# Four-layer sandwich kernel: three normalisations moved from VectorE to ScalarE, one affine step reordered

## The chip, the cores and the metric

One Trainium2 chip, one of its cores. The metric is the device time of one launch in microseconds; the median of three launches is given. A profiled launch gives the trace, in which PE is TensorE, PEld its weight loads, DVE is VectorE, ACT is ScalarE, POOL is GpSimd and SP is SyncE, which issues all DMAs here.

## What is computed

Eight sequences of 1024 tokens with 256 features go through four layers. Each layer is `x = x + LN(f(LN(x)))`, with f in turn: attention across the 16 heads of the same token (scores are 16 x 16 per token, over features of a head), a mixture of 16 experts with shared experts, a bidirectional Mamba block, and a ternary ("bit") feed-forward net with `relu(h)^2`.

```python
def _layernorm(x, axis=-1, eps=1e-05):
    m = jnp.mean(x, axis=axis, keepdims=True)
    v = jnp.var(x, axis=axis, keepdims=True)
    return (x - m) / jnp.sqrt(v + eps)
...
    x = x + _layernorm(_L0_attn_ref(_layernorm(x, axis=-1), ...
    x = x + _layernorm(_L0_ffn_ref(_layernorm(x, axis=-1), ...
    x = x + _layernorm(_L1_attn_ref(_layernorm(x, axis=-1), ...   # Mamba; its own result is also normalised, * ln_w + ln_b
    x = x + _layernorm(_L1_ffn_ref(_layernorm(x, axis=-1), ...
```

All of it is float32.

## The kernel before

A sequence is 8 tiles of 128 tokens; tiles 0 to 3 are chunk 0 and tiles 4 to 7 chunk 1. The attention of the first sequence runs alone in a phase of its own. Then there is one phase per sequence (`for seq in range(NSEQ)`), which holds the experts, the Mamba scan (8 units of 16 states) and, last, the **merged stretch**: the attention of the next sequence, tile by tile, interleaved with the closing of the Mamba layer of chunk 0 and the whole feed-forward net of this sequence. `then` says that there is a next sequence; in the eighth and last phase it is false and the stretch has no attention. All five engines run queues written out by hand; each engine takes its own in order, and semaphores tie them. An engine-wide barrier ends a phase.

Attention of tile i in the merged stretch (functions inside `attention`): ScalarE copies the transposed tile (`x_evac`, L669), PE projects (`project_qk`, L607 and L608; `project_v`, L615 and L616), ScalarE spreads q and v (`spread_q`, L676; `spread_v`, L683), VectorE multiplies q and k (`products`, L718, one instruction of 4096 elements per partition), GpSimd adds a quarter of them up (`pre_add`, L795), PE sums them by 24 matmuls with the identity (`scores`, L627), VectorE takes the maximum of the softmax and subtracts it (`maxima`, L729 and L734), ScalarE takes the exponential (`exps`, L689), GpSimd multiplies with v (`probs`, L538, 4096 elements per partition), and VectorE sums and divides (`outputs`, L750, L738, L760, L764). For the last tile `probs` is shared half and half by GpSimd and VectorE. Both have the same line, L538.

Closing of a layer for a chunk: `ln_stats` on VectorE (L423, L426), `ln_rstd` on GpSimd (L434, L436), the application on VectorE: `ln_apply` (L445: four instructions, one per tile, subtract the mean and multiply by 1/std), or with weight and bias of the Mamba norm `ln_affine` (L453, four, and L459, four), then `add_residual` on GpSimd (L469, four). Chunk 0 of the Mamba layer has three normalisations in a row: "stats0", "rstd0", "apply0" (affine), "stats1", "rstd1", "apply1", "add", "stats2", "rstd2", "apply2"; the last one feeds the transposes of chunk 0 (`xn_tensor`, L479), its copies (`xn_scalar`, L488) and the second half of the feed-forward net. The feed-forward net runs `up` (L1685, with `relu` L1911 and `square` L1920 on ScalarE) and `bit_down` (L1699, with `bit_out`, L1924) for chunk 1 first, then for chunk 0; its own closing is `f_close`.

The order around the change: VectorE runs per tile i `products(i+1)`, `maxima(i)`, `outputs(i-1)`, then what `CLOSE_LAST` names for i; GpSimd runs `pre_add(i+1)`, `probs(i)`, then what `CLOSE_LAST_POOL` names; ScalarE runs `x_evac(i+2)`, `exps(i)`, `spread_v(i+1)`, the `relu` and `bit_out` of i, `spread_q(i+2)`; PE runs `scores(i)`, `transposed(i+2)`, the `up` and `bit_down` of i, `project_qk(i+2)`, `project_v(i+2)`. Elsewhere in the kernel, in the experts' closing, ScalarE already normalises by scale and bias (`apply_close`, L1802).

## Time and profile before

| | us |
|---|---|
| median of 3 launches (lowest to highest) | 6700.57 (6697.25 to 6719.73) |
| the profiled launch, its own time | 6701.15 |
| the profiled launch, span of the trace | 6699.2 |
| seven merged stretches of about 139 us each | 975 |
| the last stretch, without attention | about 76 |

The page of the profile gives each engine's busy share of the whole span. It mixes phases with different limits, so the stretch that the change touches has to be read by itself: its busy times by engine, then what each engine waits for in it, and then the timeline of each engine.

### The profile page before, as it was taken

The numbers are of one execution on the slowest core, as the hardware profiler recorded it, in microseconds if no ns is written. First come the engines' busy times: TensorE is split into PE (matmuls) and PEld (weight loads), VectorE is DVE, ScalarE is ACT, GpSimd is POOL, SyncE is SP. The second block draws the span as 40 slices with busy tenths as digits, with TensorE's granted clock in tenths as the row PEclk, the third lists the DMA queues.
The fourth block names the chain that finished last, engine by engine and source line by source line (L and its number), as shares of the span: only waits on it lengthen the run. The fifth ranks groups of instructions, "written<-read, shape, count | busy, mean of one in ns | idle before, by whom it ended". The sixth has DMA issues, their size and how long they took to land. (4 is left out here: it accounts for less than half of the span.)

```text
span 6699.2 us, 57713 instructions
## 1 busy us (share of the span) xinstructions
PE 5622.2 (84%) x17964; PEld 3210.5 (48%) x17964; DVE 5465.3 (82%) x6032; ACT 3129.1 (47%) x6598; POOL 4306.0 (64%) x2590
## 2 busy tenths in 40 slices
PE   5788888787988879878789887898878888788887
PEld 3444455443644436444365444554445544455444
DVE  5579985899858998489984999849998599975996
ACT  1157621666216662166522775227642377423773
POOL 3268861789517885188760996619865299643984
PEclk8899999999999999999999999899999999999999
DMA  2101111111111111011110111101111011110110
GB/s 79 45 32 48 42 33 50 37 47 48 29 45 42 45 53 35 36 39 46 53 44 23 45 48 51 54 7 48 46 50 54 13 48 48 42 47 20 48 45 32
DMA packets 252054, 284.56 MB, mean 42 GB/s; under 512 B 144954, under 2 KB 209378, under 8 KB 245860
## 3 DMA queue, kind: packets, MB, share of 16 engines
q1 hardware_dynamic: 251748, 280.88, 13.0%
q8 instruction: 143, 2.34, 0.1%
q14 instruction: 163, 1.34, 0.1%
HBM read 259.76 MB, written 21.07 MB: 42 GB/s over the span
## 5 line engine op out<-in xcount | busy, mean ns | idle before, releaser
L2057 POOL TENSOR_TENSOR wk<-wk 128x1024 f32<-128x1024 f32 x1024 | 2382.8, 2360 | 22.7 <-DVE wk L1377 14.0
L1367 DVE TENSOR_TENSOR_SCAN wk<-ps,wk 128x1024 f32<-128x1024 f32 x1024 | 2311.6, 2275 | 91.5 <-ACT ps L1897 59.1
L1589 PE MATMUL ps<-wk,ident 128*128 128x512 f32 x4096 | 2033.4, 624 | 24.1 <-DVE wk L1387 24.1
L1897 ACT ACTIVATE ps<-wk,Aneg 128x255 f32<-128x255 f32 x4096 | 1701.8, 462 | 717.2 <-DVE wk L1367 705.9
L1589 PEld LDWEIGHTS ps<-wk,ident 128*128 128x128 f32 x4096 | 750.0, 200 | 653.2 <-issue 612.5
L1377 DVE TENSOR_TENSOR wk<-wk,ps 128x1024 f32<-128x1024 f32 x800 | 955.2, 1194 | 11.0 <-issue 10.9
L434 POOL TENSOR_SCALAR rstd<-mv 128x4 f32<-128x4 f32 x128 | 30.9, 242 | 1100.7 <-DVE mv L426 1100.7
L1584 PE MATMUL ps<-wk,sel 112*128 112x256 bf16 x800 | 230.1, 288 | 491.0 <-DVE wk L1377 480.7
L1532 PE MATMUL ps<-xnp,inT 128*128 128x256 f32 (+1 forms) x2048 | 561.3, 400 | 82.0 <-ACT wk L1775 62.7
L1532 PEld LDWEIGHTS ps<-xnp,inT 128*128 128x128 f32 x2048 | 397.6, 199 | 329.3 <-issue 117.3
L538 POOL TENSOR_TENSOR wk<-wk 128x4096 f32<-128x4096 f32 x64 | 529.5, 8273 | 24.2 <-ACT wk L689 23.9
L1993 POOL TENSOR_TENSOR wk<-wk 128x1024 f32<-128x1024 f32 x224 | 521.3, 2360 | 3.2
L1222 DVE TENSOR_TENSOR wk<-wk,ps 128x512 f32<-128x512 f32 x192 | 131.7, 686 | 434.6 <-PE ps L1635 433.6
L1584 PEld LDWEIGHTS ps<-wk,sel 112*128 112x128 bf16 x800 | 77.7, 97 | 815.6 <-DVE wk L1377 767.1
L1350 DVE SCALAR_TENSOR_TENSOR wk<-ps,convw,wk 128x256 f32<-128x256 f32 x768 | 370.0, 482 | 69.6 <-ACT wk L1809 49.6
L1629 PE MATMUL ps<-xnp,wk 128*128 128x512 f32 x768 | 398.0, 642 | 21.1 <-PEq L71 21.1
L795 POOL TENSOR_TENSOR wk<-wk 128x1024 f32<-128x1024 f32 x64 | 150.8, 2356 | 356.7 <-DVE wk L718 356.7
L1635 PE MATMUL ps<-xnp,wk 128*128 128x512 f32 x768 | 371.3, 606 | 0.0
L627 PE MATMUL ps<-wk,ident 128*128 128x256 f32 x1536 | 364.8, 396 | 3.0 <-DVE wk L734 1.6
L1865 ACT ACTIVATE wk<-ps 128x512 f32<-128x512 f32 x192 | 114.7, 597 | 528.0 <-PE ps L1629 528.0
L1495 PE MATMUL ps<-wk 128*128 128x256 f32 x1536 | 346.1, 382 | 0.0
L1809 ACT ACTIVATE wk<-ps,convb,convw 128x256 f32<-128x256 f32 x224 | 126.5, 565 | 440.8 <-PE ps L1532 440.8
(188 smaller groups left out, 7723.9 us busy)
## 6 DMA issues: line engine op xcount, KB each, us to landing
wk<-bc_scr SPq DMA_DIRECT2D x312, 512.0 KB, 3.6
wk<-in_wgT SPq DMA_DIRECT2D x8, 1536.0 KB, 8.1
wk<-in_wuT SPq DMA_DIRECT2D x8, 1536.0 KB, 11.2
wk<-in_wdn SPq DMA_DIRECT2D x8, 1536.0 KB, 6.9
wk<-in_x SPq DMA_DIRECT2D x16, 512.0 KB, 8.0
wk<-in_x SPq DMA_DIRECT2D x8, 1024.0 KB, 5.6
o_scr<-wk SPq DMA_DIRECT2D x64, 128.0 KB, 3.0
wk<-o_scr SPq DMA_DIRECT2D x32, 256.0 KB, 3.7
```

Of the source, the lines that this page charges most:

```text
L538: return engine.tensor_tensor(prodO[i % 2][:, heads], Es[i % 2][:, heads].rearrange("p q (a k) -> p q a k", a=1).broadcast_to([P, n, D, H] ...
L627: mm = nc.tensor.matmul(s_slot(), ident[:], prodS[i % 2][:, d, :], start=(d == order[0]), stop=(d == order[-1]))
L1350: V.scalar_tensor_tensor(out=o, in0=x[:, s:s + MC], scalar=convw[:, d, e, TAPS - 1 - j:TAPS - j], in1=o, op0=ALU.mult, op1=ALU.add)\
L1367: V.tensor_tensor_scan(h, in_time(d, flat(decay(m))), h, 0.0, ALU.mult, ALU.add).then_inc(scanned, 1)
L1377: V.tensor_tensor(hc[w % RC], hb[m % DS], col(c_row()).broadcast_to([P, NDI, MC]), ALU.mult)\
L1532: mm = nc.tensor.matmul(o, inT[:, d, k, row:row + P], xnp[:, k, x0:x0 + (XW if kind == X else MC)], start=(k == 0), stop=(k == KC - 1))
L1589: mm = nc.tensor.matmul(bank(j), ident[:], h[:, 2 * j:2 * j + 2, :] .rearrange("p e t -> p (e t)"), start=first, stop=last)
L1629: mm = nc.tensor.matmul(bank(s % 2), wgT[:, k, j * P:(j + 1) * P], xnT[:, k, c * CH:(c + 1) * CH], start=(k == 0), stop=(k == KC - 1))
L1635: mm = nc.tensor.matmul(bank(2 + s % 2), wuT[:, k, j * P:(j + 1) * P], xnT[:, k, c * CH:(c + 1) * CH], start=(k == 0), stop=(k == KC - 1))
L1897: nc.scalar.activation(decay(m)[:, e, rest(d)], dl[g % 2][:, e, rest(d)], ACT.Exp, scale=Aneg[:, d, e, n:n + 1]).then_inc(dA_done, 1)
L1993: nc.gpsimd.tensor_tensor(hb[n], hb[n], col(Bb[j % 2][:, i, :]).broadcast_to([P, NDI, MC]), ALU.mult).then_inc(pw, 1)
L2057: nc.gpsimd.tensor_tensor(hb[n], du[g % 2], col(Bb[j % 2][:, n % NB, :]) .broadcast_to([P, NDI, MC]), ALU.mult).then_inc(dbu, 1)
```

## The change

Three of the four-instruction applications of the merged stretch leave VectorE: "apply1" and "apply2" of the Mamba closing of chunk 0, and the first application of the feed-forward net's closing (chunk 1). ScalarE does them in a new function `norm_close` as `x * rstd + bias`, and GpSimd makes the bias, minus mean times rstd, in a new function `norm_bias` (two instructions on 128 x 4 elements, right behind each `ln_rstd`). ScalarE waits for the bias (`nb_made`) at the end of its turns i = 1, 4 and 6. "stats2" on VectorE moves from turn 2 to turn 3, and "rstd2" on GpSimd from turn 2 to turn 3. On VectorE, `maxima(0)` moves behind "apply0" and "stats1": the affine application now stands between `products(1)` and the first softmax maximum.

```diff
+        mbias = [area(at_bias + i * (NT // NCH), NT // NCH) for i in range(2)]
+        nbias = mbias + [area(11 * KB + KB // 2 + i * (NT // NCH), NT // NCH) for i in range(3)]
...
+            NB0 = 2
...
-            CLOSE_LAST = {1: "apply1", 2: "stats2", 3: "apply2"}
-            CLOSE_LAST_POOL = {0: "rstd1", 1: "add", 2: "rstd2"}
+            CLOSE_LAST = {3: "stats2"}
+            CLOSE_LAST_POOL = {0: "rstd1", 1: "add", 3: "rstd2"}
+            NORM_LAST = {1: 1, 4: 2}
...
                     close_step(0, "stats0", 3, 1)
                     if then:
                         products(1)
-                        maxima(0)
                     close_step(0, "apply0", 3, 1)
                     close_step(0, "stats1", 3, 1)
+                    if then:
+                        maxima(0)
                     for i in range(1, NT):
...
                         if i == 5:
                             f_close(0, "stats")
-                        if i == 6:
-                            f_close(0, "apply")
...
+                    def norm_close(cs, src, c, k):
+
+                        act.wait_ge(nb_made, 2 * (k + 1 - NB0))
+                        for i in range(CT):
+                            t = c * CT + i
+                            nc.scalar.activation(ytok[:, t, :], src[:, t, :], ACT.Identity, bias=nbias[k][:, i:i + 1],
+                                                 scale=rstd[:, t:t + 1]).then_inc(cs[4], 1)
...
                         if then and i + 2 < NT:
                             spread_q(i + 2)
+                        if i in NORM_LAST:
+                            norm_close(mcs, ytok if NORM_LAST[i] == 1 else xt, 0, 2 + NORM_LAST[i] - 1)
+                        if i == 6:
+                            norm_close(fcs, ytok, 1, 4)
...
+                    def norm_bias(cs, c, nth, k):
+
+                        pool.wait_ge(cs[2], 2 * (nth + 1))
+                        nc.gpsimd.tensor_tensor(nbias[k], mv[:, c * CT:(c + 1) * CT, 0],
+                                                rstd[:, c * CT:(c + 1) * CT], ALU.mult).then_inc(nb_made, 1)
+                        pool.wait_ge(nb_made, 2 * (k - NB0) + 1)
+                        nc.gpsimd.tensor_scalar(nbias[k], nbias[k], -1.0, None, ALU.mult).then_inc(nb_made, 1)
...
                         if i in CLOSE_LAST_POOL:
                             close_step(0, CLOSE_LAST_POOL[i], 3, 1)
+                            if CLOSE_LAST_POOL[i] != "add":
+                                level = int(CLOSE_LAST_POOL[i][-1])
+                                norm_bias(mcs, 0, 3 + level, 2 + level - 1)
                         if i == 5:
                             ln_rstd(pool, fcs, 1, 0)
+                            norm_bias(fcs, 1, 0, 4)
```

## Rows read from the trace of the kernel before

**Rows 1.** Page, part 1: busy time, share of the span and instructions per engine

```profile
PE 5622.2 (84%) x17964; PEld 3210.5 (48%) x17964; DVE 5465.3 (82%) x6032; ACT 3129.1 (47%) x6598; POOL 4306.0 (64%) x2590
```

**Rows 2.** Sums by stretch: us, then busy of PE, PEld, DVE, ACT, POOL; clock, DMA, GB/s

```profile
887.00:1026.30 139.30, 129.76 (x491) 90.09 (x489) 127.59 (x115) 31.74 (x70) 95.76 (x32) 0.98 0.11 19
...
5805.00:5944.50 139.50, 129.98 (x485) 90.39 (x484) 127.58 (x115) 31.73 (x70) 95.71 (x32) 0.96 0.11 19
6622.90:6694.60 71.70, 60.40 (x216) 39.67 (x215) 22.16 (x66) 21.91 (x42) 15.63 (x22) 0.98 0.02 8
```

**Rows 3.** Waits of PE in the first merged stretch: total, times, longest

```profile
PE ps L615 <- ACT wk L683: 6.1, 2, 3.5
PE ps L1699 <- ACT wk L1920: 2.3, 1, 2.3
```

**Rows 4.** Timeline of DVE, first merged stretch: start, us, what, count

```profile
901.35 0.42 DVE L734 TENSOR_TENSOR wk<-ps,mx 128x256 f32<-128x256 f32 x1
901.69 11.72 DVE L453 SCALAR_TENSOR_TENSOR ytok<-ytok,mv,lnw 128x256 f32<-128x256 f32 x4
...
927.08 7.08 DVE L445 TENSOR_SCALAR ytok<-ytok,mv,rstd 128x256 f32<-128x256 f32 x4
...
956.58 6.67 DVE L445 TENSOR_SCALAR ytok<-xt,mv,rstd 128x256 f32<-128x256 f32 x4
...
1002.52 6.02 DVE L445 TENSOR_SCALAR ytok<-ytok,mv,rstd 128x256 f32<-128x256 f32 x4
```

**Rows 5.** Timeline of DVE in the scan, where GpSimd is idle

```profile
798.25 1.66 DVE L453 SCALAR_TENSOR_TENSOR ytok<-ytok,mv,lnw 128x256 f32<-128x256 f32 x4
```

**Rows 6.** Timeline of POOL, first merged stretch; in brackets: idle before, and releaser

```profile
901.06 2.35 POOL L795 TENSOR_TENSOR wk<-wk 128x1024 f32<-128x1024 f32 x1 [2.95 <-DVE wk L718]
904.34 8.79 POOL L538 TENSOR_TENSOR wk<-wk 128x4096 f32<-128x4096 f32 x1 [0.93 <-ACT wk L689]
...
932.46 2.98 POOL L469 TENSOR_TENSOR xt<-xt,ytok 128x256 f32<-128x256 f32 x4 [0.23 <-DVE ytok L445]
...
949.69 0.22 POOL L434 TENSOR_SCALAR rstd<-mv 128x4 f32<-128x4 f32 x1
...
951.00 2.37 POOL L795 TENSOR_TENSOR wk<-wk 128x1024 f32<-128x1024 f32 x1
```

**Rows 7.** Timeline of ACT, first merged stretch

```profile
921.85 0.42 ACT L689 ACTIVATE wk<-wk 128x256 f32<-128x256 f32 x1 [6.97 <-DVE wk L734]
...
924.43 0.39 ACT L676 ACTIVATE wk<-ps 128x256 f32<-128x256 f32 x1
```

**Rows 8.** Timeline of PE, first merged stretch

```profile
907.53 1.13 PE L615 MATMUL ps<-wk 128*128 128x256 f32 x4
...
922.58 1.66 PE L615 MATMUL ps<-wk 128*128 128x256 f32 x4 [2.64 <-ACT wk L683]
...
924.49 6.40 PE L627 MATMUL ps<-wk,ident 128*128 128x256 f32 x24
...
958.72 5.45 PE L627 MATMUL ps<-wk,ident 128*128 128x256 f32 x24
...
1001.33 5.34 PE L627 MATMUL ps<-wk,ident 128*128 128x256 f32 x24
...
1012.37 0.92 PE L1699 MATMUL ps<-wk 128*128 128x256 f32 x3 [2.26 <-ACT wk L1920]
```

**Rows 9.** Instructions that write ytok, ACT: duration ns min/median/max, first and last start

```profile
L1802 ACT ACTIVATE ytok<-ytok,wk,rstd x32: 585/587/602, 401.6 to 6144.2; 128x256 f32<-128x256 f32 x32
```

**Rows 10.** Sums by stretch, 6.8 us behind a PE gap of 1.87 and of 2.64 us

```profile
512.90:519.70 6.80, 6.65 (x20) 3.28 (x21) 6.66 (x9) 4.26 (x9) 6.80 (x4) 1.00 0.00 0
...
922.60:929.40 6.80, 6.80 (x23) 5.11 (x24) 6.70 (x4) 2.22 (x5) 6.80 (x2) 0.75 0.15 16
```

**Rows 11.** Timeline of the last phase: ACT, then PE

```profile
6636.67 0.60 ACT L1911 ACTIVATE wk<-ps 128x512 f32<-128x512 f32 x1 [0.60 <-PE ps L1685]
...
6641.79 14.08 PE L1699 MATMUL ps<-wk 128*128 128x256 f32 x64 [1.72 <-ACT wk L1920]
```

More of the change, by code:

```diff
@@ L182, in build @@
         shift = area(at + 2 * MC + DS // 2 * NDI, NT // NCH)
+        at_bias = at + 2 * MC + DS // 2 * NDI + NT // NCH
         at = 128 * KB
@@ L1002, in build @@
                 "cm sig gated out_mm out_ev xn_mm xn_ev xe_mm xe_ev xe_nb c_part kept pw psig",
-                "sel_in wt_in h_mm relu_done sq_done f_mm f_ev x_out",
+                "sel_in wt_in nb_made h_mm relu_done sq_done f_mm f_ev x_out",
             )
@@ L1018, in build @@
                  cm, sig, gated, out_mm, out_ev, xn_mm, xn_ev, xe_mm, xe_ev, xe_nb, c_part, kept, pw, psig) = ms_
-                (sel_in, wt_in, h_mm, relu_done, sq_done, f_mm, f_ev, x_out) = fs_
+                (sel_in, wt_in, nb_made, h_mm, relu_done, sq_done, f_mm, f_ev, x_out) = fs_
                 e_added, e_xn_ready = ecs[5], ecs[7]
```

## The prediction, made before the changed kernel was run

> **What bounds the kernel now.** The page [rows 1] has PE at 84% and VectorE at 82%, so it can't say which of them a change in one stretch helps. I went to the sums by stretch: of the first merged stretch of 139.3 us (the first line; the second is the seventh stretch, the third the last phase's), PE is busy 129.8 us and VectorE 127.6 us, ScalarE only 31.7 us [rows 2]; the seven such stretches agree within 0.1 us in VectorE's busy time. That is nearly a tie, and the busy time of VectorE needs a second look, since a group's busy time counts an instruction that is held as busy. The timeline of VectorE shows it: four affine instructions L453 take 11.72 us, four L445 take 7.08, 6.67 and 6.02 us [rows 4], where the same four L453 take 1.66 us while GpSimd is idle [rows 5]. The timeline of GpSimd beside it names the cause. L453 begins at 901.69 under `pre_add` (901.06 to 903.41) and ends at 913.41, 0.28 us behind the end of `probs(0)` (904.34 + 8.79 = 913.13) [rows 4, 6]. L445 of 927.08 similarly ends with the additions L469 that follow `probs(1)`. So VectorE is held whenever one of these forms meets a GpSimd instruction on SBUF; the products L718, with one operand in PSUM, are not held beside GpSimd. The Trainium skill (SBUF — State Buffer, on the shared port pair) says that the two engines contend for one pair of ports, that it is "an exclusive lock, not a bandwidth split", and that the first to start keeps it for its instruction; the ends at 913.41 and 913.13 agree.
>
> Held time per stretch: 11.72 - 1.66 = 10.1 us for L453 and, at 4 x 0.41 = 1.6 us unheld, 5.4, 5.0 and 4.4 us for the three L445, 25 us in all. What is it worth? The waits of PE say: PE stands still 6.1 us for `spread_v` (two times, 2.64 and 3.5 us) and 2.3 us for the squares [rows 3], and nearly nowhere else. Behind the first of these gaps the granted clock is 0.75 over 6.8 us, half of that time at the lower level (1.2 GHz) [rows 10]: the four L615 take 1.66 instead of 1.13 us and the 24 matmuls of `scores` 6.40 instead of 5.45 [rows 8], 1.5 us lost. The second gap costs as much. From 942 us on, PE hardly stops. **PE therefore bounds the second half of the stretch**, VectorE and GpSimd the first, and the change can win PE's idle time, not VectorE's 25 us.
>
> **The change, step by step** (first stretch; times of its trace, new times worked out from durations).
>
> 1. *The affine step ahead of `maxima(0)`.* `products(1)` ends at 900.98, and `pre_add(1)` starts 0.08 us later on its signal [rows 6]; L453 follows `products(1)` in VectorE's own queue without a wait, so it starts ahead of it. After the first L453 (0.4 us) I let GpSimd take its turn, because L469 and L445 alternate when they meet: four L469 take 2.98 us and VectorE's L445 beside them stretch as well [rows 6]. So `pre_add(1)` ends at 903.7, the other seven affine instructions run unheld at 0.40 us each from then: 906.2. Statistics, 1.6 us: 907.85. `maxima(0)` takes 0.87 us and ends at 908.7 (before 901.35 + 0.42 = 901.77 [rows 4]), 6.9 us late. The alternative bounds: VectorE keeps its turn through all eight (2 us sooner), or is held like before (it can't be by `probs(0)`, which needs `exps(0)`, hence `maxima(0)`).
> 2. *What hangs on `exps(0)`.* It now starts at 908.8; `probs(0)` starts 4.9 us late, at 909.3 instead of 904.34 [rows 6], and ends at 918.1. ScalarE's `spread_v(1)` ends at 909.4, and `project_v(2)`, which PE has at 907.53 [rows 8], waits for it: a **new PE gap of 1.95 us**. From exp to `spread_q` there are 2.97 us in the next turn (921.85 to 924.82) [rows 7], so `spread_q(2)` ends at 911.75 and `products(2)` runs 911.8 to 916.1 (before from 916.63).
> 3. *The clock behind the new gap.* After a PE gap of 1.87 us in the scan the clock stayed at 1.00, after 2.64 us it fell to half [rows 10]. 1.95 is close to the former: I take no drop, and 1.6 us per stretch as the other bound.
> 4. *PE from there.* `project_v(2)` at 909.5, `scores(1)` 910.8 to 916.2. Then every input is early: `spread_v(2)` at 917.8 (PE needs it at 921.8), `pre_add(2)` at 922.3 (needed two thirds through `scores(2)`, 926.6), `pre_add(3)` at 936.4 (938.9), so both old gaps and both drops of the clock vanish (the second gap of 3.5 us taken to cost as much clock as the first). Gained: 2.64 + 3.5 + 2 x 1.55 = 9.2; paid: 1.95. `scores(4)` starts at 951.4 instead of 958.72 [rows 8]: **-7.3 us**.
> 5. *GpSimd.* Added: three bias pairs. `ln_rstd` takes 1.31 us (949.69 to 951.00) [rows 6]; two more small instructions are about 2 x 0.3 = 0.6 us (bounds 0.5 and 1.2, by L434 and by the second instruction of `ln_rstd`). All are covered: GpSimd ends `probs(3)` at 956.3, the moved "rstd2" with its bias at 958.2, `pre_add(5)` at 960.5, which `scores(5)` needs at 971. The "stats2" that it waits for is at 951.9. Its queue is never ahead of PE by less than 2.5 us after tile 3. If that cover went, each us of it would cost one.
> 6. *ScalarE.* Each of the twelve activations takes 0.587 us [rows 9], 0.49 apart: 2.0 us per group. First group: bias at 920.0, ScalarE comes to it at 922.3, next needed at 928.6. Second: 966.6 to 968.5, `xn_tensor` on PE at 972.9. Third: 995.5 to 997.5, `exps(7)` at 1000.5. So nothing. The Trainium skill (ScalarE: Activation LUTs, rules for kernel authors) speaks against such a move: multiplications and additions belong on VectorE, which is faster per element. Unheld that is so here, 0.41 against 0.587 us, and by the rule the change costs 2.1 us per stretch; but held, VectorE's four take 6.0 to 7.1 us, and ScalarE is busy 31.7 of 139.3 us.
> 7. *The end of the stretch.* The last held L445 (6.02 us at 1002.52) [rows 4] stood ahead of `maxima(7)`, to 1008.5. Now that follows `scores(7)`, which ended at 1001.33 + 5.34 = 1006.67 [rows 8] and moves by 7.2: 999.5. `exps(7)` 1000.5, the last two relu and squares to 1004.65, `bit_down(4)` from 1004.65 instead of 1012.37 [rows 8]: -7.7. On the other branch `probs(7)` on GpSimd ends at 1006.9; VectorE's own half of it is held till then and ends at 1009.0; before it ended at 1008.5 + 0.8 (`maxima`) + 5.3 (`outputs(6)`) + 2.3 = 1016.9: -7.9. Both branches feed the attention's output and the last closing, so the stretch ends **7.7 us earlier**. Its remainder (about 27 us to the barrier) is unchanged.
> 8. *The last phase.* No attention and no GpSimd load: nothing is held there, so the change only costs. ScalarE reaches the first group behind relu(5) (6636.67) [rows 11] and waits for the bias until 6639.5; with 2.0 us of its own the squares of up(7) end 2.35 us late, and `bit_down(0)` (6641.79, behind a gap of 1.72 us [rows 11]) sees a gap of 4.1 us, which drops the clock: +1.6. The second group stands behind `bit_out(3)` and ahead of the transposes: +1.2. The third delays the last squares: +0.5. **+5.7 us** (bounds 2 and 8).
>
> Sum: 7 x (-7.7) + 5.7 = -48.2. The profiled launch took 6701.15 us, of which 6699.2 is its span; the median of the launches is 6700.57, 0.6 us less. **Predicted 6653 us**, -0.7%.
>
> **Rivals.**
> - *A: VectorE keeps its turn through the affine step.* Then `maxima(0)` ends 2 us sooner, no PE gap arises, and each stretch gains 9.65: 6701 - 67.5 + 5.7 = **6639**. For it: VectorE starts 0.08 us ahead of `pre_add(1)` and its instructions queue without a wait. Against: L445 and L469 alternate.
> - *B: the clock falls behind the new gap* (1.95 is between 1.87 and 2.64): 6.1 per stretch, **6664**.
> - *C: VectorE's time was the bound.* All 25 us return in every stretch: 6701 - 175 + 6 = **6532**. Against: PE has only 9.5 us of idle time in the stretch [rows 2].
> - *D: slower.* ScalarE, in order, stands at a bias wait, with `x_evac` and thus PE's projections queued behind it. The first group decides from the point at which its bias is later than 926.6 (I have 920.0), the third later than 998.5 (986). For the kernel to be slower by 0.3%, the wait must reach (48 + 20) / 7 = 9.7 us past that in each stretch: **6721**. For it: the wait sits on GpSimd, behind a `probs` of 8.8 us; one more such instruction in front would do it. Against: slack of 6.6 and 12 us.
> - *E: the change doesn't do what it says*: the holds only move, to another VectorE form or because `pre_add` and `probs` close up, and half the gain goes: 6701 - 27 + 6 = **6680**.
>
> **How the numbers follow.** Forecast (within 6 us) 0.48, A 0.14, B 0.2, C 0.03, D 0.04, E 0.11. The likeliest case gives 6653. The range takes in A with 3 us for the last phase and B with the upper bound of the last phase and some clock elsewhere: 6636 to 6674, leaving out C, D and E, 0.18. Faster by over 0.3% (20 us, below 6680.5; about what a measurement of this kernel can tell from no change) holds for the forecast, A, B, C and half of E: 0.9. Slower by over 0.3% is D, 0.04; the rest, 0.06, is within.
>
> **What the profile would show.** L453 four in about 4.5 us, followed by `maxima(0)` ending near 908.7 on the old clock; no L445 between the first and last `outputs`; VectorE's busy time in the stretch down to about 103 us and new VectorE waits for PE; a PE gap near 2 us at L615 at 907.5, and none at the second and third L615 of before; stretches of 131.6 us; the last phase about 6 us longer, with a PE gap of 4 us ahead of L1699. Wrong if PE has gaps behind L469, L795 or the new ScalarE instructions, or if the clock falls early in the stretch.

## The result, and the profile after

The changed kernel takes **6628.49 us** (median of 4 launches, 6624.72 to 6634.68) beside 6707.52 us for the kernel before on the same chip (6697.25 to 6719.73): ratio **0.9872**, 95% interval 0.9861 to 0.9884 (ratios and intervals here and below are those on record; the plain quotient of these two medians is 0.9882). I had said 6653 us, 6636 to 6674, so the time lies below my range. The profiled launch took 6625.42 us, its span 6623.6, against 6701.15 and 6699.2 before.

The page, part 1, of the changed kernel (engine, busy us, share, instructions), to hold against [rows 1]:

```profile
PE 5575.1 (84%) x17964; PEld 3176.4 (48%) x17964; DVE 5277.5 (80%) x5936; ACT 3180.0 (48%) x6694; POOL 4311.5 (65%) x2638
```

VectorE lost 188 us of busy time, PE 47, and the kernel 76. PE executes the same 17964 matmuls in less busy time. So part of the gain is the clock of PE and not less work for it.

To see where it went I cut both traces at the same instructions: the start of each phase's scan part (its first gate matmul), `products(0)` of the merged stretch (in the last phase, where there is none, the last instruction of the Mamba output's gating), and the next phase's start.

| us | before | after | change |
|---|---|---|---|
| first phase (attention of sequence 0) | 233.4 | 235.5 | +2.1 |
| experts and scan, eight phases, **not touched by the edit** | 5219.6 | 5194.6 | -25.0 |
| merged stretch with its tail to the next phase, seven | 1170.0 | 1111.3 | -58.7 |
| last stretch, without attention | 76.3 | 82.2 | +5.9 |
| sum | 6699.3 | 6623.6 | -75.7 |

**The merged stretch.** First the sums by stretch of the changed kernel (us; busy of PE, PEld, DVE, ACT, POOL; clock, DMA share, GB/s): the stretch that answers to the first of [rows 2], seven microseconds behind the new PE gap, and two tails of the stretch; then the same tails in the kernel before.

```profile
884.20:1018.60 134.40, 128.07 (x492) 89.22 (x491) 102.45 (x108) 38.81 (x83) 97.03 (x40) 0.99 0.13 24
...
908.00:915.00 7.00, 7.00 (x29) 5.77 (x29) 4.58 (x2) 0.73 (x2) 7.00 (x1) 0.83 0.01 2
...
1018.50:1044.20 25.70, 12.38 (x56) 8.59 (x57) 16.44 (x48) 3.97 (x11) 13.73 (x19) 0.79 0.45 164
1827.60:1853.60 26.00, 12.36 (x56) 8.58 (x56) 16.46 (x48) 3.95 (x10) 13.74 (x19) 0.78 0.45 163
```

```profile
1028.50:1053.70 25.20, 13.83 (x57) 9.69 (x57) 16.55 (x49) 4.07 (x11) 13.24 (x19) 0.71 0.44 166
1843.80:1871.70 27.90, 13.76 (x57) 9.70 (x57) 17.39 (x54) 4.07 (x11) 13.97 (x20) 0.76 0.41 151
```

VectorE's busy time falls from 127.6 to 102.5 us: the held time is gone. The tails show a thing I had not looked at before: from the first transpose of the attention's output (L637) to the next phase the kernel before takes 25.1 to 25.3 us in three phases, 27.5 to 28.1 in three and 29.3 in one; the changed one 25.5 to 26.0 in all. Stretch and tail together take 165.1 us in three phases before, 167.9 in three and 170.9 in one, and 158.7 to 159.1 after. What tells them apart begins at `bit_down(4)`. These are its 64 matmuls in the first and in the second stretch of the kernel before:

```profile
1012.37 14.08 PE L1699 MATMUL ps<-wk 128*128 128x256 f32 x64 [2.26 <-ACT wk L1920]
...
1827.57 15.75 PE L1699 MATMUL ps<-wk 128*128 128x256 f32 x64 [2.27 <-ACT wk L1920]
```

Behind the same gap they take 14.08 us in the three short stretches and 15.7 to 15.8 in the four long ones, so in those the clock fell there. The closing behind them comes as much later, and from the end of the matmuls to the next phase there are 28.3 us instead of 27.2 (29.6 in the longest stretch, where `scores(3)` also took 7.60 instead of 6.00 us). The changed kernel has a gap of 1.72 us there and takes 14.08 us in all seven stretches.

The timeline of VectorE, first stretch of the changed kernel (start, us, what, count; in brackets the idle time before, and the releaser). This stretch begins 3.00 us earlier on the trace's clock than it did before (885.52 instead of 888.52 us, counted from the start of the trace, at the end of a scan part of 650 instead of 655 us), so a start of before has to be lowered by that much to be compared:

```profile
893.59 4.39 DVE L722 TENSOR_TENSOR wk<-wk,ps 128x4096 f32<-128x4096 f32 x1
897.89 3.76 DVE L457 SCALAR_TENSOR_TENSOR ytok<-ytok,mv,lnw 128x256 f32<-128x256 f32 x4
901.58 1.66 DVE L463 SCALAR_TENSOR_TENSOR ytok<-ytok,rstd,lnb 128x256 f32<-128x256 f32 x4
...
905.30 0.42 DVE L738 TENSOR_TENSOR wk<-ps,mx 128x256 f32<-128x256 f32 x1
...
908.76 4.42 DVE L722 TENSOR_TENSOR wk<-wk,ps 128x4096 f32<-128x4096 f32 x1 [3.04 <-ACT wk L680]
```

L457 is L453 of before: 3.76 instead of 11.72 us [rows 4]. `maxima(0)` ends at 905.72, and the products wait for ScalarE. The timelines of GpSimd, ScalarE and PE in the same stretch:

```profile
898.06 2.52 POOL L799 TENSOR_TENSOR wk<-wk 128x1024 f32<-128x1024 f32 x1 [2.95 <-DVE wk L722]
906.25 8.83 POOL L542 TENSOR_TENSOR wk<-wk 128x4096 f32<-128x4096 f32 x1 [5.67 <-ACT wk L693]
916.48 0.20 POOL L2041 TENSOR_TENSOR wk<-mv,rstd 128x4 f32<-128x4 f32 x1
916.76 0.24 POOL L2044 TENSOR_SCALAR wk<-wk 128x4 f32<-128x4 f32 x1
```

```profile
920.81 2.06 ACT L1815 ACTIVATE ytok<-ytok,wk,rstd 128x256 f32<-128x256 f32 x4
```

```profile
906.49 1.66 PE L619 MATMUL ps<-wk 128*128 128x256 f32 x4 [1.90 <-ACT wk L687]
...
908.40 6.40 PE L631 MATMUL ps<-wk,ident 128*128 128x256 f32 x24
...
949.84 5.45 PE L631 MATMUL ps<-wk,ident 128*128 128x256 f32 x24
...
1002.94 14.08 PE L1704 MATMUL ps<-wk 128*128 128x256 f32 x64 [1.72 <-ACT wk L1933]
```

`pre_add(1)` starts 0.17 us behind L457 and takes 2.52 us; VectorE is held for it alone, then the other instructions run free. On PE the two gaps of 2.6 and 3.5 us [rows 3] are replaced by one of 1.90 us, and behind it the clock is at the lower level for part of the time: 0.83 over 7 us, L619 takes 1.66 us as behind the old gap and `scores(1)` 6.40 us [rows 8]. `scores(4)` starts 64.32 us into the stretch instead of 70.20 and `bit_down(4)` at 117.42 instead of 123.85. With the tail it is 158.7 us instead of 165.14, where the kernel before had its shortest: **-6.4 us per stretch**, and -8.4 on the mean of the seven, since the kernel before had its shortest in three only. PE's waits over 1 us in the stretch sum to 4.8 us (below: total, times, longest); before they were 8.4 [rows 3] and the same 1.2 for the transposed tile:

```profile
PE ps L619 <- ACT wk L687: 1.9, 1, 1.9
PE ps L1704 <- ACT wk L1933: 1.7, 1, 1.7
PE ps L1690 <- ACT xnp L492: 1.2, 1, 1.2
```

**The last stretch.** ScalarE and PE in the last phase, beside [rows 11]:

```profile
6558.06 2.07 ACT L1815 ACTIVATE ytok<-ytok,wk,rstd 128x256 f32<-128x256 f32 x4 [1.74 <-POOL wk L2044]
```

```profile
6562.70 15.77 PE L1704 MATMUL ps<-wk 128*128 128x256 f32 x64 [4.10 <-ACT wk L1933]
```

ScalarE waits 1.74 us for the bias, PE's gap ahead of `bit_down(0)` grows from 1.72 to 4.10 us, and the 64 matmuls behind it take 15.77 us, where 14.08 is usual (1002.94 above).

**The part that the edit does not touch.** Each phase's experts and scan run the same instructions in both kernels (1694 matmuls, 577 VectorE instructions), yet in these two kernels take either about 655 or about 650 us. In the kernel before four of the first seven were long (655.0 to 655.5) and three short; after, all seven are short (649.8 to 650.4), and the last phase, which has a shorter scan part, took 643.5 instead of 648.5. The sums by stretch of the kernel before: a long and a short scan part; then one unit of 16 states in each; then seven microseconds at the turn of that unit:

```profile
233.40:888.50 655.10, 558.21 (x1694) 300.89 (x1695) 537.79 (x577) 354.02 (x743) 428.37 (x271) 0.94 0.12 41
1053.70:1703.70 650.00, 552.43 (x1694) 296.85 (x1695) 537.58 (x577) 353.82 (x743) 428.44 (x271) 0.95 0.12 41
...
650.90:708.90 58.00, 51.55 (x158) 28.07 (x157) 55.81 (x44) 40.45 (x87) 46.71 (x29) 0.94 0.13 46
1467.20:1523.50 56.30, 48.58 (x158) 26.32 (x157) 55.75 (x43) 40.36 (x87) 46.73 (x29) 1.00 0.15 48
...
660.00:667.00 7.00, 7.00 (x20) 4.18 (x19) 7.00 (x4) 6.44 (x11) 3.08 (x3) 0.74 0.21 78
1476.30:1483.30 7.00, 6.31 (x27) 4.49 (x26) 7.00 (x4) 6.44 (x11) 3.08 (x3) 1.00 0.34 77
```

```profile
670.23 0.69 DVE L1393 TENSOR_TENSOR ytok<-ps,pb 128x512 f32<-128x512 f32 x1 [1.65 <-PE ps L1559]
...
1484.82 0.68 DVE L1393 TENSOR_TENSOR ytok<-ps,pb 128x512 f32<-128x512 f32 x1
```

(The last fence is VectorE's timeline in the two units.) VectorE's busy time is the same in both, 55.8 us, and nearly fills the unit. In the long one the granted clock is 0.94 (0.74 at the turn, so half of those microseconds at the lower level), PE's 158 matmuls take 3 us more, and VectorE once waits 1.65 us for them; in the short one the clock is 1.00 and VectorE does not wait: 58.0 against 56.3 us. I call the two ways **courses**, but they are sums of single places. From one gating (L1387) to the next the units of a long phase take 58.0, 58.0, 58.5 and 58.0 us where those of a short one take 56.4, 57.9, 58.5 and 56.3, and the part ahead of the first gating takes 242.9 instead of 240.8 us; so two of these units are long in both courses. The waits of VectorE at a unit's turn over the whole trace (total, times, longest), of the kernel before and of the changed one:

```profile
DVE ytok L1393 <- PE ps L1559: 42.6, 26, 1.7
```

```profile
DVE ytok L1399 <- PE ps L1564: 25.0, 16, 1.6
```

Ten such waits less make 17.6 us. The parts ahead of the first gating are 10.3 us shorter in sum, and a few tenths per phase are lost again at the end of the scan.

### The profile page after: what moved, and what is told of

Same layout as the page of the kernel before. It is cut to its first block and busy times, and to the rows that moved or that the text cites. A ratio compares the mean times of both kernels' runs of the same rounds, so it can differ in the third digit from the quotient of the medians.

```text
span 6623.6 us, 57737 instructions
## 1 busy us (share of the span) xinstructions
PE 5575.1 (84%) x17964; PEld 3176.4 (48%) x17964; DVE 5277.5 (80%) x5936; ACT 3180.0 (48%) x6694; POOL 4311.5 (65%) x2638
## 5 line engine op out<-in xcount | busy, mean ns | idle before, releaser
L722 DVE TENSOR_TENSOR wk<-wk,ps 128x4096 f32<-128x4096 f32 x64 | 282.5, 4415 | 70.5 <-ACT wk L680 70.5
```

## The experiments

The theory that I took to the chip: of the 75.7 us only 7 x 6.4 less 5.9 are the direct worth of the edited work, and the rest comes from the course that each phase takes, set by when PE's pauses fall, not by how much work there is. (For the 13.6 us of the rest that lie in the stretches and tails this did not hold: see `e11`.) The rival: the edit itself makes the scan part cheaper, or each idle microsecond simply costs one.

### One half of the change at a time

`e1_affine_only` is the kernel before with the affine closing ahead of the first maximum and nothing moved to ScalarE:

```diff
                     if then:
                         products(1)
-                        maxima(0)
                     close_step(0, "apply0", 3, 1)
                     close_step(0, "stats1", 3, 1)
+                    if then:
+                        maxima(0)
```

> The kernel before with one edit: maxima(0) stands behind apply0 and stats1; the three normalisations stay on VectorE. Theory (PE bounds the merged stretch, the rest of a phase runs in one of two courses, told apart by where the granted clock falls): L453 takes about 4.5 us instead of 11.7, but apply1 is still held by probs(1) and now PE has three gaps (1.9 us at project_v(2), about 3 us at project_v(4), each with a fall of the clock behind it); the stretch is 0 to 4 us shorter than the 165.1 us from products(0) to the next phase, 2 us as the middle, so -14 us by itself. From a phase's start to products(0) each phase takes 650 or 655 us, in whatever mixture. Rival (the affine step is where the change's gain comes from): stretch 8 us shorter or more, total near 6640.

Measured: 6666.35 us beside 6700.95, ratio 0.9943 (0.9927 to 0.9960). The stretches with tail take 161.8 us in four phases and 164.5 in three, sum 1141.0 against 1170.0; with the shorter tail that is 3.3 us less than 165.14. In the three longer ones `bit_down(4)` again takes 15.7 us behind a gap of 2.3. VectorE's timeline, first stretch, and PE's waits in it:

```profile
902.01 3.77 DVE L453 SCALAR_TENSOR_TENSOR ytok<-ytok,mv,lnw 128x256 f32<-128x256 f32 x4
...
925.11 8.44 DVE L445 TENSOR_SCALAR ytok<-ytok,mv,rstd 128x256 f32<-128x256 f32 x4
```

```profile
PE ps L615 <- ACT wk L683: 4.4, 2, 2.5
```

The affine application runs free, as in the full change, but the next application now meets GpSimd for longer (8.44 us; 7.08 before [rows 4]), and PE's two gaps shrink from 6.1 to 4.4 us only. I had priced this half at 2 us (0 to 4) per stretch; 3.3 lies inside. The scan parts sum to 4571.1 us, exactly as before, four long and three short, but in another order.

`e2_norms_only` is the changed kernel with `maxima(0)` back in its old place:

```diff
                         products(1)
+                        maxima(0)
                     close_step(0, "apply0", 3, 1)
                     close_step(0, "stats1", 3, 1)
-                    if then:
-                        maxima(0)
```

> The changed kernel with maxima(0) put back ahead of apply0: only the three normalisations are on ScalarE. Theory: L453 takes 11.7 us again, PE keeps its gap of 2.6 us with the fall of the clock behind it, the second gap (3.5 us and its fall) is gone, and the end of the stretch gains another 0.5: stretch 5.5 us shorter than 165.1, 3 us longer than in the changed kernel if its own gap of 1.9 us and fall (3.4 us in all) are counted against; last phase +5.8 us as in the changed kernel. Total 6701 - 38 + 6 = 6669, less up to 25 us if all phases take the short course of 650 us. Rival (the change by itself shortens the part of the phase that it does not touch): that part is 650 us in all eight phases here too, because the edits on ScalarE and GpSimd are all in. By the theory of two courses the mixture is free.

Measured: 6656.65 us, 0.9926 (0.9907 to 0.9944). Stretches 159.5 to 161.1 us, the shortest 5.7 us under 165.14, sum 1120.2; the last stretch 82.2, as in the full change, since the affine step has no part in it. PE's wait in the first stretch:

```profile
PE ps L619 <- ACT wk L687: 2.6, 1, 2.6
```

So the normalisations are the larger half, and the halves are not additive: 3.3 and 5.7 us make 6.4 together. The half with the normalisations removes one of PE's old gaps and leaves the other (2.6 us); the affine step then turns those 2.6 us into 1.9. Three of its seven scan parts are near 655, two near 650, and one each at 652.5 and 653.5: sum 4572.2. Neither half moved the scan sum; together they did.

### The first and the third application back on VectorE

`e10_apply1_dve` returns only "apply1" to VectorE:

```diff
-            CLOSE_LAST = {3: "stats2"}
+            CLOSE_LAST = {1: "apply1", 3: "stats2"}
...
-            NORM_LAST = {1: 1, 4: 2}
+            NORM_LAST = {4: 2}
```

> The changed kernel with only apply1 of the Mamba closing back on VectorE, at the end of turn 1. Theory: its first L449 is held by probs(1) until about 928.2, products(3) and maxima(2) follow 7 us later than now, spread_v(3) reaches PE 3 us late, with a fall of the clock behind that gap: each of seven stretches 4.5 us longer (163.2 us), the last phase 3 to 4 us shorter, total about 6656 and the courses on top. Rival (PE is ahead far enough that one hold costs nothing): stretch within 0.5 us of 158.7.

Measured: 6673.04 us, 0.9956 (0.9942 to 0.9971). Stretches 163.5 us, 164.8 in three: 4.8 us above the full change, the sum 1148.5 instead of 1111.3. VectorE's timeline, first stretch, and PE's waits in the second:

```profile
927.49 7.38 DVE L449 TENSOR_SCALAR ytok<-ytok,mv,rstd 128x256 f32<-128x256 f32 x4
```

```profile
PE ps L619 <- ACT wk L687: 5.0, 2, 3.1
```

PE stands still 3.1 us more, and behind that second gap `scores(3)` takes 7.13 instead of 5.45 us: together the 4.8 us. My forecast of the total, 6656 us with the courses on top, was 17 us too low; the scan parts are 16.0 us longer than in the changed kernel.

`e11_fapply_dve` returns only the feed-forward net's application:

```diff
                         if i == 5:
                             f_close(0, "stats")
+                        if i == 6:
+                            f_close(0, "apply")
...
-                        if i == 6:
-                            norm_close(fcs, ytok, 1, 4)
```

> The changed kernel with only the feed-forward closing's first application back on VectorE. Theory: held by probs(6) again, it puts maxima(7) 1.9 us later, of which 0.7 us reaches the end of the stretch (159.4 us), since probs(7) waits for the additions on GpSimd anyway; the last phase 0.5 us shorter; total 6628.5 + 4.5 = 6633 and the courses on top. Rival: the full 1.9 us reach the end, stretch 160.6.

Measured: 6637.8 us, 0.9906 (0.9890 to 0.9923). Stretches 159.26 us, against 158.7; in three phases 162.55, the sum 1124.8. PE's waits in the second stretch:

```profile
PE ps L1706 <- ACT wk L1935: 2.3, 1, 2.3
PE ps L619 <- ACT wk L687: 1.9, 1, 1.9
```

The first stretch is one of the three longer ones; PE's timeline there:

```profile
1005.34 15.77 PE L1706 MATMUL ps<-wk 128*128 128x256 f32 x64 [2.29 <-ACT wk L1935]
```

The two are held for much the same time on VectorE (7.4 us, and 6.02 for the other before [rows 4]), and at the stretch's shorter time in each kernel one is worth 4.8 us and the other 0.6. The first stands ahead of the products that PE waits for; the third lengthens the 1.7 us gap ahead of `bit_down(4)` to 2.3. But behind that longer gap the clock can fall again: the three longer stretches take 15.77 us there instead of 14.08. (The other half of their 3.3 us is `scores(1)`, 7.6 instead of 6.0 us behind the gap of 1.90 us that all seven have; that it belongs to this application is not shown.) On the mean of the seven stretches the kernel with the first application back is 5.3 us longer and the one with the third 1.9: 0.6 of wait, 0.7 of clock behind it, and the rest at `scores(1)`.

All kernels of this document agree on the gap ahead of `bit_down(4)`. In the five that have the third application on VectorE (the kernel before, `e1`, `e7`, `e8`, `e11`) it is 2.25 to 2.29 us, and in 21 of 35 stretches the 64 matmuls behind it take 15.7 to 15.8 us. In the eight that have it on ScalarE the gap is 1.72 us, and they take 14.08 us in all 56 stretches. So most of what the kernel before spent in its four long stretches is the price of this one held application, and taking it away belongs to the edit. **Held time is worth what PE waits behind it, and what the clock does behind that wait.**

### The cost of the last phase

`e3_last_on_dve` leaves the last phase as it was before and everything else as changed:

```diff
+            on_act = seq + 1 < NSEQ
-            CLOSE_LAST = {3: "stats2"}
+            CLOSE_LAST = {3: "stats2"} if on_act else {1: "apply1", 2: "stats2", 3: "apply2"}
...
-                        if i == 6:
+                        if i == 6 and on_act:
                             norm_close(fcs, ytok, 1, 4)
```

> The changed kernel, but in the last phase, which has no attention, the three normalisations are on VectorE again. Theory: the last stretch returns from 82.1 to 76.3 us, PE's gap ahead of bit_down(0) from 4.10 to 1.72 us, all seven other stretches are unchanged: -5.8 us, 6622.7. Rival (ScalarE costs nothing there, the last phase is longer by its clock alone): no change within 2 us.

Measured: 6625.31 us, 0.9885 (0.9870 to 0.9900). The last stretch takes 76.32 us, the old figure to the tenth: so the 5.9 us are the three groups on ScalarE. But the kernel as a whole is only 3 us under the full change by the median, and its profiled span is 4 us over it (6627.8). By the same cuts the eight scan parts are 8.2 us longer, the seven stretches 3.3, the last stretch 5.9 shorter. Sums by stretch of its first two scan parts:

```profile
234.10:889.40 655.30, 558.35 (x1694) 300.95 (x1695) 537.90 (x577) 354.05 (x743) 428.37 (x271) 0.94 0.12 41
1046.50:1701.80 655.30, 558.06 (x1693) 300.68 (x1694) 538.00 (x577) 354.03 (x743) 428.38 (x271) 0.94 0.12 41
```

In these two phases this kernel has the code of the changed one, to the instruction, and takes 655.3 us where that took 650.0 and 650.4. **The course of a phase is no property of its instructions.** Its first stretch is shorter in turn, 157.14 us instead of 158.7, and the timeline of PE and the sums by stretch there show why:

```profile
910.41 1.13 PE L619 MATMUL ps<-wk 128*128 128x256 f32 x4 [1.90 <-ACT wk L687]
```

```profile
910.00:917.00 7.00, 6.59 (x30) 5.42 (x31) 4.31 (x1) 2.65 (x7) 6.83 (x1) 1.00 0.01 2
```

The same gap of 1.90 us, and behind it the clock stays at the upper level. The fall behind the gap costs 1.56 us, which is my step 3's other bound (1.6). It can cost twice that: in the third and fourth stretch of `e3` `scores(1)` takes 7.65 and 7.60 us instead of 6.40, and `bit_down(4)` starts 1.6 us later than in the changed kernel.

### The gap of 1.90 us taken away

`e4_exp_behind` is the changed kernel with ScalarE's turn 0 reordered, so that `spread_v(1)`, for which PE waits, no longer stands behind `exps(0)`:

```diff
                         if then:
-                            exps(i)
+                            if i:
+                                exps(i)
...
                             spread_q(i + 2)
+                        if then and i == 0:
+                            exps(0)
```

> The changed kernel, but in turn 0 ScalarE takes spread_v(1), relu(2), relu(3) and spread_q(2) ahead of exps(0), which they do not need. Theory: the wait for maxima(0) no longer stands ahead of PE's inputs; the gap of 1.9 us ahead of project_v(2) and the fall of the clock behind it (scores(1) 6.4 instead of 5.45 us) are gone, each of seven stretches is 3.4 us shorter (155.3 us): 6628.5 - 24 = 6605, plus up to 5 us for each phase that changes its course. Rival (GpSimd bounds the stretch once the holds are gone): probs does not move, stretch shorter by under 1 us.

Measured: 6607.87 us, 0.9857 (0.9843 to 0.9872). The stretch takes 155.22 us, 3.5 less: 1.9 of gap and 1.6 of clock. PE's waits in the second stretch no longer name L619:

```profile
PE ps L1704 <- ACT wk L1933: 1.7, 1, 1.7
```

The last stretch is 85.6 us instead of 82.2, though the edit issues nothing there: PE's waits in it are the same, and its clock is 0.90 over the last 87 us, beside 0.94 over the last 86: 32 matmuls L1690 take 15.70 us instead of 14.01, and the 64 of `bit_down(4)` 15.70 instead of 14.08, behind the same gap of 2.25 us. The first scan part was long (655.3), the others short.

### Idle time at the end of each phase

If the course depends on timing, a microsecond of nothing should move it. At the end of each of the seven phases ScalarE copies four tiles onto themselves, waits for that and only then goes to the barrier:

```diff
                         act_close()
+                        for n in range(1):
+                            nc.scalar.copy(ytok[:, 0:4, :], ytok[:, 0:4, :]).then_inc(idled, 1)
+                            act.wait_ge(idled, n + 1)
```

One copy takes 1.06 us; `e5` and `e6` add one and two of them to the changed kernel, `e7` and `e8` to the kernel before.

> The changed kernel, and at the end of each of the first seven phases ScalarE copies four tiles onto themselves once (about 1.05 us, result unchanged), so that each next phase starts about 1 us later against the clock's falls. Theory (the 650 or 655 us from a phase's start to products(0) is the same code in two courses, picked by when the phase starts relative to the falls of the clock): direct cost 7 x 1.05 = 7.4 us; some phases change to 655 us, each of these with no edit in it, total 6636 to 6671. Rival (the change itself shortened that part by 5 us in five phases): all phases stay at 650 us, total 6636.

> The same with two such copies, about 2.1 us per phase. Theory: direct cost 15 us; phases in the long course where the start falls so, total 6643 to 6678, and the share of long phases differs from that of the kernel with one copy. Rival: 650 us in all phases, total 6643.

> The kernel before, with one such copy at the end of each of the first seven phases. Theory: direct cost 7.4 us; the mixture of long (655) and short (650) phases changes from five long and three short, in either direction, and the tail behind the heads (25.2 us after a long, 27.9 us after a short one) with it; total 6690 to 6725. Rival: mixture as before, total 6708.

> The kernel before, with two such copies. Theory: direct cost 15 us, the mixture changes again; total 6695 to 6735. Rival: mixture as before, total 6716.

| | idle added | ratio to before, 95% | seven scan parts, sum | seven stretches with tail, sum |
|---|---|---|---|---|
| before | 0 | 1 | 4571.1 | 1170.0 |
| `e7_before_idle1` | 7.4 | 0.9992 (0.9983 to 1.0002) | 4550.9 | 1182.0 |
| `e8_before_idle2` | 14.8 | 1.0022 (1.0010 to 1.0035) | 4568.2 | 1185.3 |
| changed kernel | 0 | 0.9872 (0.9861 to 0.9884) | 4551.1 | 1111.3 |
| `e5_after_idle1` | 7.4 | 0.9930 (0.9914 to 0.9947) | 4558.2 | 1123.9 |
| `e6_after_idle2` | 14.8 | 0.9960 (0.9946 to 0.9975) | 4567.7 | 1139.4 |

Medians: 6693.04 (`e7`), 6716.33 (`e8`), 6649.19 (`e5`) and 6672.89 us (`e6`). `e7` is the telling one; sums by stretch, its first scan part, and ScalarE's timeline:

```profile
234.00:883.90 649.90, 552.38 (x1694) 296.87 (x1695) 537.56 (x578) 353.77 (x743) 428.00 (x271) 0.95 0.12 41
```

```profile
1050.12 1.06 ACT L1955 COPY ytok<-ytok 128x1024 f32<-128x1024 f32 x1
```

The kernel before with 7.4 us of idling added is not slower that can be measured, and all its seven scan parts are short (649.9 to 650.4). Its total lies within my theory's 6690 to 6725 us and below the rival's 6708; that every phase would be short I had not expected. Its stretches are 12.0 us longer in sum, more than the 7.4 put in: `bit_down(4)` takes 15.7 to 15.8 us in all seven, where in the kernel before it did so in four. So the 20 us that the changed kernel gained in these seven scan parts are to be had from the old kernel by waiting; the 58.7 us of the stretches are not. In the other direction the changed kernel's span grows by 22 us with the same 7.4 us (6645.4), and by 50 with 14.8 (6673.6). The rival's rule of one for one would give ratios of 1.0011, 1.0022, 0.9883 and 0.9894 for `e7`, `e8`, `e5` and `e6`: it holds for `e8` alone, whose scan parts changed their mixture all the same. Nor are there only two times for a scan part: `e5` has seven between 648.7 and 653.5 us, none of them long, and the shortest of all is one of 647.7 in `e6`. `e6` shows both courses, and one between, in one kernel:

```profile
234.40:889.70 655.30, 558.47 (x1694) 301.09 (x1695) 537.79 (x578) 353.95 (x743) 427.94 (x271) 0.94 0.12 41
...
1052.20:1702.00 649.80, 556.64 (x1694) 298.46 (x1695) 537.93 (x578) 353.57 (x743) 428.06 (x271) 0.94 0.12 42
```

The second line is short although PE's busy time is nearly that of the long course (556.6 us): the clock fell there too, but not where VectorE was about to wait for PE.

### A version that beats both

`e9_both` puts `e3` and `e4` together: the last phase as before, and `exps(0)` behind the spreads (the diffs are the two above).

> The changed kernel with both edits of e3_last_on_dve and e4_exp_behind: VectorE normalises in the last phase, and in turn 0 exps(0) comes last on ScalarE. Theory: the seven stretches take 155.2 us as in e4, the last 76.3 instead of 85.6 us: 6607.9 - 9.3 = 6599, give or take 5 us for each phase that takes the other course. Rival (the two edits share a gain): 6605 or more.

Measured: **6596.16 us** (6593.51 to 6600.09) beside 6702.19, ratio 0.9844 (0.9830 to 0.9859). Stretches 155.2 us (one of 155.6), last stretch 76.32, scan parts 648.6 and then 649.8 to 650.3. The first stretch in the sums, and PE in the last phase, with the old gap of 1.72 us ahead of `bit_down(0)` [rows 11]:

```profile
885.00:1020.00 135.00, 128.64 (x511) 90.81 (x510) 103.03 (x114) 39.94 (x88) 100.97 (x44) 1.00 0.14 29
```

```profile
6566.97 14.08 PE L1707 MATMUL ps<-wk 128*128 128x256 f32 x64 [1.72 <-ACT wk L1936]
```

## Why the prediction missed

Step by step, as the prediction put them:

1. *The affine step ahead of `maxima(0)`*: right. `pre_add(1)` took its turn after one instruction, and `maxima(0)` ended at 905.7; my 908.7, less the 3.00 us by which the stretch began sooner, is 905.7. Rival A is out.
2. *What hangs on `exps(0)`*: right. The gap was 1.90 us (1.95 forecast), `products(2)` at 908.76 (911.8 less 3.00 is 908.8).
3. ***The clock behind the new gap*: wrong.** I took no drop, since 1.95 was nearest to the row at 1.87 us. The clock fell in all seven stretches; `e3`'s first stretch, where it stayed at the upper level, is 1.56 us shorter. In the stretch this is rival B: 6.1 forecast, 6.4 measured at its shortest. The same gap with and without a fall in `e3`, and that of 2.26 us with and without one in the kernel before, show that the length of a gap alone does not decide; reading a threshold out of two rows was the error.
4. *PE from there*: the old gaps and their drops went as said. `scores(4)` was 5.9 us earlier instead of 7.3; the missing 1.4 are step 3's.
5. *GpSimd*: right. Bias at 917.0 (920.0 less 3.00 is 917.0), the two small instructions 0.44 us of work, and no wait of PE or ScalarE for them in the stretch. Rival D is out.
6. *ScalarE*: right. 2.06 us per group where I said 2.0, and the two groups ahead of `bit_down(4)` and the transposes cause no new wait of PE in the stretches that I read (the first, second and seventh). The Trainium skill's rule (ScalarE: Activation LUTs, rules for kernel authors) would have cost the change 2.1 us per stretch; `e10` has one of the three back on VectorE and is 4.8 us slower per stretch, because it is held 7.38 us there. Where GpSimd is at work on SBUF beside it, the measurement decides against the rule.
7. *The end of the stretch*: `bit_down(4)` 6.4 instead of 7.7 us earlier, again by step 3. **Wrong in "Its remainder (about 27 us to the barrier) is unchanged"**: stretch with tail took 165.14 us in three phases before and 14.0 us more than that in sum in the other four; after, all seven are within 0.4 us in sum of 158.7, which is the 13.6 us that 7 x 6.4 leaves of 58.7. The step took the gap ahead of `bit_down(4)` to shrink and put the clock behind it at nothing; the runs showed a fall behind the gap of 2.26 us in four of seven stretches, 1.7 us in the matmuls and 1.1 or more in the tail, and none behind 1.72 us (with the application back, `e11` has three such falls again). It was there to be read: the clock was 0.98 in the first stretch and 0.96 in the seventh [rows 2].
8. *The last phase*: right, +5.9 against +5.7, with the gap of 4.1 us and the 1.7 us of clock in their places.

**What failed most is the sum itself**: 7 x (-7.7) + 5.7 takes everything outside the stretch as it was in one profiled launch. That part is 5200 us long and went from 5219.6 to 5194.6. For the stretches with their tails and the last stretch the sum says -48.2, and they gave -58.7 + 5.9 = -52.8; that this is so near is partly luck, since step 3 put the gain some 9 us too high and step 7 left out 13.6 us. With -52.8 alone the profiled launch would have taken 6701.15 - 52.8 = 6648 us, inside my range. The remaining 22.9 us are the 25.0 in the scan parts, less 2.1 in the first phase, and they carry the time below the range. I had three phases of 650 and four of 655 us before me in the trace and did not look: the bound for "unchanged" was there to be read. If all seven and the last go long, the scan parts are some 15 us longer than before, if all go short 25 shorter. Part of that comes back in the stretches of the kernel before: behind each of its three short scan parts stands a stretch of 167.9 us, and the 165.1 stand behind long ones only.

C (VectorE's 25 us return in every stretch) and E (the holds only move) are out: VectorE's busy time fell to 102.5 us, as forecast, and the stretch by 6.4. E describes `e1`, though, where the next application is held 8.44 us in place of 7.08.

**What is shown and what is not.** Shown: the course is not in the instructions (`e3`), it moves with idle time of 1 us (`e7` against before), in the long unit the clock falls at its turn and VectorE waits 1.65 us for PE; the third application's hold is what lets the clock fall at `bit_down(4)` (`e11`). Not shown: what at a phase's start picks the course, and why the clock falls behind one gap and not behind another of the same length. The sums by stretch stand for one profiled launch of each kernel; the launches of the kernel before lie between 6687.7 and 6719.7 us, so its mixture need not be the same in each. I only shifted phases, and never held the clock up over a unit's turn. Nor did I try to give GpSimd and VectorE separate data in time so that L457's own hold (3.76 against 1.66 us) goes as well.

## What to carry to other kernels

Price a held instruction by the wait of the bounding engine that stands behind it: of two applications held 6 to 7 us each, one was worth 4.8 us and the other 0.6 in the shorter stretches, and the second up to 1.7 more where the clock fell behind its wait. Where identical stretches of the kernel before differ among themselves (here 650 and 655 us for the same instructions), write that spread into the range of any edit that moves when they start, for each of them; in this case it gave 25 of the 76 us. And before taking credit for time that comes from outside the edited lines, delay the old kernel by a microsecond per phase and see whether it gets that time too.

## What the runs showed that I had not expected

- A scan part of the same 1694 matmuls and 577 VectorE instructions takes 650 or 655 us by where the clock falls in it (647.7 to 655.5 over all kernels); a unit 56.3 or 58.0 us. The fall at a unit's turn costs VectorE, the busiest engine there, a wait of 1.65 us. In the profiled launches the changed kernel stayed on the short course in every phase; the kernel before changed to and fro.
- A copy of 1.06 us at each phase's end put the kernel before on the short course in all seven phases: 7.4 us of idling that cost nothing that can be measured (0.9992). The same copies cost the changed kernel 22 us of span.
- A PE gap of 2.25 to 2.29 us ahead of the same 64 matmuls was followed by a fall of the clock in 21 of 35 stretches (15.7 to 15.8 instead of 14.08 us), one of 1.72 us in none of 56.
- Behind the same PE gap of 1.90 us the clock fell in one stretch (0.83 over 7 us) and stayed at the upper level in another (1.00), in kernels with the same code up to there.
- VectorE's four affine instructions and GpSimd's addition shared their time: VectorE's first ran, then GpSimd's, then the others, 3.76 us in all instead of 1.66, with GpSimd's 2.52. The Trainium skill (SBUF — State Buffer, on the shared port pair) calls it an exclusive lock for each instruction; the order of turns seen here agrees with that.
